# Middle graph layers: bias with the scaled own rows, a high and low part of the relu, a three-pass product, scaling out on ACT

**Profile.** One profiled execution on the slowest core, in us unless ns is written; L12 is line 12 of the kernel. 1 busy time (PEld: TensorE's weight loads), 2 busy tenths in 40 slices (PEclk: granted clock), 3 DMA queues, 4 the chain that ended last, 5 costly groups with the idle time before them and its releaser, 6 DMA issues. The chain is left out here.

```text
span 5059.2 us, 130677 instructions
## 1 busy us (share of the span) xinstructions
PE 4675.5 (92%) x26692; PEld 3817.6 (75%) x26692; DVE 3708.6 (73%) x11356; ACT 2457.3 (49%) x9976; POOL 2256.3 (45%) x3759
## 2 busy tenths in 40 slices
PE   1896777799899998999979999999999998899999
PEld 1332222688788887888868888888888886899999
DVE  5998666777466665666658888888888886677777
ACT  0001333466444433434438888888888885233333
POOL 0564888322276665766654444444444442000000
PEclk9998999899999999999989999999999998899999
DMA  1000212577577776777755555555555553788888
GB/s 26 0 0 27 60 60 58 180 243 241 176 211 211 209 209 177 212 209 211 211 169 175 174 176 176 174 174 175 174 175 176 174 174 104 240 278 280 281 280 261
DMA packets 788408, 875.74 MB, mean 173 GB/s; under 512 B 103448, under 2 KB 656177, under 8 KB 788356
## 3 DMA queue, kind: packets, MB, share of 16 engines
q1 hardware_dynamic: 680436, 746.75, 46.7%
q0 software_dynamic: 56304, 77.18, 6.6%
q10 hardware_dynamic: 51616, 51.26, 3.1%
HBM read 592.60 MB, written 358.90 MB: 188 GB/s over the span
## 5 line engine op out<-in xcount | busy, mean ns | idle before, releaser
L1379 POOL DMA_INDIRECT others<-features,row x782 | 799.7, 1023 | 375.5 <-PE ps_sum L1403 172.4
L1769 ACT ACTIVATE ex<-ps_log,nmx 128x64 f32<-128x64 f32 x3128 | 934.7, 325 | 49.2 <-DVE nmx L1712 1.3
L1464 ACT ACTIVATE hT<-ps_sum,gbT 128x128 f32<-128x128 f32 x1564 | 490.6, 365 | 768.2 <-PE ps_sum L1403 747.1
L1413 PE MATMUL ps_out<-gw_sb,hT 128*128 128x256 f32 x3128 | 805.2, 380 | 0.0
L1643 PE MATMUL ps_tok<-xn,w 128*128 128x257 f32 x3128 | 741.5, 380 | 0.6 <-DVE w L1725 0.6
L1769 ACT ACTIVATION_READ_ACCUMULATOR ex<-ps_log,nmx 128x1 f32 x3128 | 680.9, 218 | 0.0
L1447 DVE TENSOR_SCALAR y<-ps_out,cinv 128x256 f32<-128x256 f32 x782 | 378.4, 484 | 402.6 <-PE ps_out L1413 401.4
L1643 PEld LDWEIGHTS ps_tok<-xn,w 128*128 128x128 f32 x3128 | 593.0, 190 | 84.7 <-DVE w L1725 1.3
L1403 PE MATMUL ps_sum<-pick,others 128*128 128x128 f32 x3128 | 571.5, 278 | 9.7 <-DMA others<-features,row 9.7
L1413 PEld LDWEIGHTS ps_out<-gw_sb,hT 128*128 128x128 f32 x3128 | 535.8, 191 | 40.8 <-issue 0.4
L1592 POOL DMA_INDIRECT others<-features,row x391 | 433.1, 1108 | 177.6 <-POOL row L1309 87.2
(11 more groups left out here) (309 smaller groups left out, 10419.1 us busy)
## 6 DMA issues: line engine op xcount, KB each, us to landing
own<-features SPq DMA_DIRECT2D x1173, 128.0 KB
features<-y SPq DMA_DIRECT2D x782, 128.0 KB
slice_weights<-w SPq DMA_DIRECT2D x391, 256.0 KB, 2.1
o_w<-slice_weights SPq DMA_DIRECT2D x195, 512.0 KB
x_rows<-y SPq DMA_DIRECT2D x391, 128.0 KB
xres<-in_x SPq DMA_DIRECT2D x390, 128.0 KB
o_x<-x_rows SPq DMA_DIRECT2D x195, 256.0 KB
out<-o_o SPq DMA_DIRECT2D x195, 256.0 KB
```

Of the source, the lines that this page charges most:

```text
L1379: nc.gpsimd.indirect_dma_start(out=others[b][:], out_offset=None, in_=source[0:NT * P, :], in_offset=bass.IndirectOffsetOnAxis(ap=row[:, r ...
L1413: last = nc.tensor.matmul(ps_out[b], hT[:, q, f * P:(f + 1) * P], k["w"][:, f, :], start=(f == 0), stop=(f == FC - 1))
L1464: last = nc.scalar.activation(hT[:, q, part], ps_sum[q][:, part], ACT.Relu, bias=k["bT"][:, f:f + 1])
L1769: nc.scalar.activation(ex[:, b, part], ps_log[b][:, part], ACT.Exp, bias=nmx[:, b, h:h + 1], accum_out=tot[:, b, h:h + 1]).then_inc(exp_do ...
```

**Starting point.**

| what | value |
| --- | --- |
| time, median of 3 runs | 5057.7 us (5055.79 to 5058.04) |
| profiled execution, its own time | 5061.21 us |
| profiled execution, its span | 5059.2 us |
| mean granted TensorE clock | 0.98 |
| TensorE matmul (PE) busy | 4675.5 us, 92% |
| TensorE weight load (PEld) busy | 3817.6 us, 75% |
| VectorE (DVE) busy | 3708.6 us, 73% |
| ScalarE (ACT) busy | 2457.3 us, 49% |
| GpSimd (POOL) busy | 2256.3 us, 45% |

**Computes.**

```python
def _gcn_conv(x, W, b, row, col, val, n):
    h = x @ W
    msg = val[:, None] * h[col]
    out = jax.ops.segment_sum(msg, row, num_segments=n)
    return out + b

for W, b in ((W0, b0), (W1, b1), (W2, b2)):
    val = _gcn_norm(row, col, n)
    x = jax.nn.relu(_gcn_conv(x, W, b, row, col, val, n))
```

**Patch.** The bias is added where the own rows are scaled, by one DVE operation with two steps. ACT takes the relu straight from PSUM and rounds it to a high part in fp32r; DVE subtracts that from the relu and leaves a low part. The projection becomes `split_product`, three passes (high with high weights, high with low weights, low with high weights) for each of its two chunks; the weights are split once, at the start. Scaling out goes from DVE to ACT, behind the high part of the next tile. Not shown: all three bias vectors are now loaded spread over the partitions, and none turned (`gbT` is gone).

```diff
@@ -212,8 +212,8 @@
         gw_sb = sb("gw_sb", [P, LAYERS, FC, D])
-        gb_sb = sb("gb_sb", [P, D])
-        gbT = sb("gbT", [P, LAYERS, FC])
+        gw_parts = [sb(f"gw_{part}", [P, LAYERS - 1, FC, D], FP32R) for part in ("high", "low")]
+        gb_sb = sb("gb_sb", [P, LAYERS, D])
         bias_pick = sb("bias_pick", [P, P], FP32R)
         gb_parts = sb("gb_parts", [P, D], FP32R)
         blog_parts = sb("blog_parts", [P, INNER], FP32R)
...
@@ -370,12 +368,15 @@
                         dve.wait_ge(log_done, H + (f + 1) * H)
                         ch.link(nc.vector.tensor_tensor(heads(product[:, f, :]), heads(psW[:]), scale, ALU.mult))
                     ch.link(nc.vector.tensor_tensor(heads(blog[:]), heads(blog[:]), scale, ALU.mult))
+                    later = gw_sb[:, 1:LAYERS, :, :]
+                    ch.link(nc.vector.tensor_copy(gw_parts[0][:], later))
+                    ch.link(nc.vector.tensor_tensor(gw_parts[1][:], later, gw_parts[0][:], ALU.subtract))
...
@@ -988,7 +989,7 @@
                 graph_layer(nc, l, dict(
                     NT=NT, D=D, FC=FC, table=tables[l], after=tables[l + 1], ident=ident, iota=iota,
                     slot_row=slot_row, slot_node=slot_node, slot_dinv=slot_dinv, own_scale=own_scale, cinv=cinv,
-                    w=gw_sb[:, l + 1, :, :], bT=gbT[:, l, :], node_sums=node_sums, overflow_i=overflow_i), sb, ps, sem)
+                    w_parts=[part[:, l, :, :] for part in gw_parts], b=gb_sb[:, l, :], node_sums=node_sums, overflow_i=overflow_i), sb, ps, sem)
             else:
                 last_layer(nc, dict(
                     NT=NT, D=D, FC=FC, H=H, C=C, IC=IC, INNER=INNER, LAST=LAST, table=tables[l], x=x,
...
@@ -1323,7 +1324,7 @@
         others = [sb(f"others{i}", [P, D], c=c) for i in range(G)]
         row = sb("row", [P, RING], I32, c)
         pick = sb("pick", [P, B, P], c=c)
-        hT = sb("hT", [P, B, D], c=c)
+        hT = [sb(f"hT_{part}", [P, B, D], FP32R, c) for part in ("high", "low")]
         y = sb("y", [P, B, D], c=c)
         ps_sum = [ps(f"ps_sum{l}_{i}", [P, D], c=c) for i in range(B)]
         ps_out = [ps(f"ps_out{l}_{i}", [P, D], c=c) for i in range(2)]
...
@@ -1335,7 +1336,8 @@
         own_scaled = sem("own_scaled", c)
         picks = sem("picks_made", c)
         sums = sem("sums_done", c)
-        relu_done = sem("relu_done", c)
+        high_done = sem("high_done", c)
+        low_done = sem("low_done", c)
         outs_done = sem("outs_done", c)
         y_done = sem("y_done", c)
         y_out = [sem(f"y_out{i}", c) for i in range(B)]
...
@@ -1393,7 +1395,7 @@
                     pe.wait_ge(own_scaled, t.n + 1)
                     pe.wait_ge(picks, t.n + 1)
                     if t.reused(B):
-                        pe.wait_ge(relu_done, t.plus(1 - B).n)
+                        pe.wait_ge(low_done, t.plus(1 - B).n)
                     for f in range(FC):
                         part = slice(f * P, (f + 1) * P)
                         nc.tensor.matmul(ps_sum[q][:, part], scaled_own[:, q, part], ident[:], is_transpose=True,
...
@@ -1406,12 +1408,12 @@
                 def project(t):
                     b, q = t.slot(2), t.slot(B)
-                    pe.wait_ge(relu_done, t.n + 1)
+                    pe.wait_ge(low_done, t.n + 1)
                     if t.reused(2):
                         pe.wait_ge(y_done, t.plus(-1).n)
                     for f in range(FC):
-                        last = nc.tensor.matmul(ps_out[b], hT[:, q, f * P:(f + 1) * P], k["w"][:, f, :],
-                                                start=(f == 0), stop=(f == FC - 1))
+                        last = split_product(nc, ps_out[b], [part[:, q, f * P:(f + 1) * P] for part in hT],
+                                             [part[:, f, :] for part in k["w_parts"]], f == 0, f == FC - 1)
                     last.then_inc(outs_done, 1)
                 for t in steps(pe, -2, NT, G, end=NT, ahead=2, buffers=G):
                     at(t, 2, aggregate)
...
@@ -1436,36 +1438,41 @@
                     dve.wait_ge(own_in[b], t.uses(B) * 16 + 16)
                     if t.reused(B):
                         dve.wait_ge(sums, t.plus(1 - B).n)
-                    V.tensor_scalar_mul(scaled_own[:, b, :], own[:, b, :],
-                                        k["own_scale"][:, bass.ds(t.n, 1)]).then_inc(own_scaled, 1)
-
-                def scale_out(t):
-                    b, q = t.slot(2), t.slot(B)
-                    dve.wait_ge(outs_done, t.n + 1)
+                    V.scalar_tensor_tensor(scaled_own[:, b, :], own[:, b, :], k["own_scale"][:, bass.ds(t.n, 1)],
+                                           k["b"], ALU.mult, ALU.add).then_inc(own_scaled, 1)
+
+                def low_part(t):
+                    q = t.slot(B)
+                    dve.wait_ge(high_done, t.n + 1)
                     if t.reused(B):
-                        dve.wait_ge(y_out[q], t.uses(B) * 16)
-                    V.tensor_scalar(y[:, q, :], ps_out[b], k["cinv"][:, bass.ds(t.n, 1)], None,
-                                    ALU.mult).then_inc(y_done, 1)
+                        dve.wait_ge(outs_done, t.plus(1 - B).n)
+                    V.scalar_tensor_tensor(hT[1][:, q, :], ps_sum[q], 0.0, hT[0][:, q, :], ALU.max,
+                                           ALU.subtract).then_inc(low_done, 1)
                 for t in steps(dve, -3, NT, B, end=NT, ahead=3):
                     at(t, 3, pick_others)
+                    at(t, 1, low_part)
                     at(t, 3, scale_own)
-                    at(t, 0, scale_out)
             @block.scalar
             def _(act):
-                def relu(t):
+                def high_part(t):
                     q = t.slot(B)
                     act.wait_ge(sums, t.n + 1)
                     if t.reused(B):
                         act.wait_ge(outs_done, t.plus(1 - B).n)
-                    for f in range(FC):
-                        part = slice(f * P, (f + 1) * P)
-                        last = nc.scalar.activation(hT[:, q, part], ps_sum[q][:, part], ACT.Relu,
-                                                    bias=k["bT"][:, f:f + 1])
-                    last.then_inc(relu_done, 1)
-                for t in steps(act, 0, NT, B):
-                    relu(t)
+                    nc.scalar.activation(hT[0][:, q, :], ps_sum[q], ACT.Relu).then_inc(high_done, 1)
+
+                def scale_out(t):
+                    b, q = t.slot(2), t.slot(B)
+                    act.wait_ge(outs_done, t.n + 1)
+                    if t.reused(B):
+                        act.wait_ge(y_out[q], t.uses(B) * 16)
+                    nc.scalar.activation(y[:, q, :], ps_out[b], ACT.Copy,
+                                         scale=k["cinv"][:, bass.ds(t.n, 1)]).then_inc(y_done, 1)
+                for t in steps(act, -1, NT, B, end=NT, ahead=1):
+                    at(t, 1, high_part)
+                    at(t, 0, scale_out)
 def last_layer(nc, k, sb, ps, sem):
```

More of the change, by code:

```diff
@@ L275, in gnn_ffn @@
                 pairs += [
-                    (gb_sb[:], spread(gb[LAYERS - 1], [[1, D]])),
+                    *((gb_sb[:, l, :], spread(gb[l], [[1, D]])) for l in range(LAYERS)),
                     (wfx_sb[:], W_fx.rearrange("(f p) n -> p f n", p=P)),
@@ L285, in gnn_ffn @@
                 ]
-                LOADS = 16 * (len(pairs) + 1 + LAYERS)
+                LOADS = 16 * (len(pairs) + 1)
                 @block.sync
@@ L292, in _ @@
                     with nc.allow_non_contiguous_dma("small vectors, once"):
-                        for l in range(LAYERS):
-                            sp.dma_start(gbT[:, l, :], gb[l].rearrange("(f p) -> p f", p=P)).then_inc(loaded, 16)
                         sp.dma_start(bx_sb[:], b_x.rearrange("(h c) -> c h", c=C)).then_inc(loaded, 16)
@@ L376, in _ @@
                                                     ident[:, P // 2:P // 2 + 1].to_broadcast([P, P]), ALU.add))
-                    for parts, whole, n in ((gb_parts, gb_sb, D), (blog_parts, blog, INNER)):
-                        ch.link(nc.vector.tensor_copy(high_part[:, 0:n], whole[:]))
+                    for parts, whole, n in ((gb_parts, gb_sb[:, LAYERS - 1, :], D), (blog_parts, blog[:], INNER)):
+                        ch.link(nc.vector.tensor_copy(high_part[:, 0:n], whole))
                         ch.link(nc.vector.tensor_copy(parts[0:P // 2, :], high_part[0:P // 2, 0:n]))
```

**Forecast.** The loop over TensorE, ACT and DVE was to bound the kernel: about 3.4 us for two tiles, 1.70 us a tile against 1.565, so 782 tiles lose about 95 us, plus some 2 us for splitting weights: 5150 us, range 5080 to 5220.

**After the run.** New time over old: 1.032, so slower.

The changed kernel takes 5219.26 us (5219.11 to 5219.54) against 5057.87 us for the kernel before on the same chip: a ratio of 1.032 (95% interval 1.0308 to 1.0332), 161 us slower. The profiled execution has a span of 5217.4 us.

What follows compares the result with a forecast made beforehand.

Steps and rivals of the forecast that it cites:

- the ring: Middle layers, TensorE to ACT to DVE and back: about 3.4 us for two tiles, 1.70 us a tile against 1.565.
- aggregation: TensorE, first matmul of a tile's aggregation to the first of the projection two tiles back: 0.67 us.
- projection until its last end: TensorE, six matmuls starting 0.12 us apart, until the last result: 0.60 + 0.28 = 0.88 us.
- two operations on ACT and two on DVE, overlap taken off: Scaling out 0.47, high part 0.38, low part and scaled own rows about 0.42 us each, less about 0.2.
- hand-overs between engines: Four hand-overs between engines in one pass, estimated at about 0.35 us together.
- The overlap of back-to-back operations: Estimate of about 0.2 us taken off the sum for operations that overlap back to back.
- preparing the weights and biases: At the start: splitting the weights once was to add some 2 us.
- TensorE's own 1.39 us a tile: Middle layers: with the six-matmul projection at 0.72 us, TensorE's own work falls to about 1.39 us a tile.
- The gain without the ring, 135 us: Middle layers: were TensorE's own work still the limit, 782 tiles would gain about 135 us.
- the 4935 us of the rival: Overlap brings the loop below 2.8 us, TensorE limits at 1.39 to 1.42 us a tile; chance of faster 0.14.

**Why the prediction was right, and what it had too small.**

**The main cause.** The change is 161 us slower (5219.3 against 5057.9 us) because it closed a ring through three engines that is longer than two tiles of TensorE's work: the aggregation of a tile, the projection, scaling out and the next high part on ACT, then the low part and the scaled own rows on DVE, which the aggregation two tiles later waits for. It takes 3.51 us on average, 1.753 us a tile, where a tile took 1.565. That this ring is the cause is shown twice: with the own rows scaled ahead of the low part on DVE the kernel took 5065.9 us, and with scaling out moved one step later on ACT 5056.6 us. Neither takes any work away, so the loss did not come from the amount of work on an engine. The Trainium skill, "Trainium Architecture — The Big Picture", section "Inside one NeuronCore", says that each engine runs its own stream and meets the others only through semaphores; the trace shows what follows for a tuned order: TensorE idle 27 us in 200, ended by a wait for DVE, with no engine full.

**The direction and the mechanism: right.** The forecast was 5150 us with a range of 5080 to 5220; the measured 5219.3 lies just within, less than 1 us from its end. It named this ring, edge by edge. That a cut in one member of the ring is worth half per tile was shown on TensorE: with the product of the high part and the low weights left out, 0.23 us a tile less work gave 0.116 us a tile, and 5122.1 us.

**The size: too small.** The forecast loss was 93 us against 161. A small part is arithmetic: the terms of the ring add up to 3.39 us, 1.695 us a tile, 0.13 us over 1.565, and 782 tiles then lose 102 us and not the 95 that were written. The larger part is the length of the ring, measured at 3.51 us. As means of the 143 passes from 1400 to 1900 us in which TensorE waited, against the forecast:

| part of the ring | forecast, us | measured, us |
| --- | --- | --- |
| aggregation | 0.67 | 0.66 |
| projection until its last end | 0.88 | 0.95 |
| two operations on ACT and two on DVE, overlap taken off | 1.49 | 1.57 |
| hand-overs between engines | 0.35 | 0.33 |

Two terms were mis-sized. The six matmuls of the projection were taken to start 0.12 us apart throughout, but the second starts 0.20 us after the first. And scaling the own rows with the bias took 0.476 us where 0.42 was taken from another two-step operation. The overlap of back-to-back operations and the hand-overs were estimates with no row behind them: the overlap, put at 0.2 us, measured 0.18; the hand-overs, of which the ring has three and not four, measured 0.18 us from TensorE to ACT, 0.08 from ACT to DVE and 0.08 from DVE to TensorE. The missing 0.12 us, half of it for each of 782 tiles, is 46 us; with the 102 that makes 148, and the middle layers lost 145.5 us.

Two further terms: preparing the weights and biases cost 3.7 us and not 2, and the last layer took 7.4 us more with unchanged code. The latter was in no sum. It was there in five of the six kernels tried after, within 0.5 us, but in the kernel with two passes the layer was back at 1603.9 us at the same granted clock; what causes it stays open.

**TensorE's own 1.39 us a tile: nearly right.** In the kernel with the own rows ahead of the low part, the 240 tiles from 1400 to 1900 us in which TensorE never waited started 1.42 us apart on average, 0.03 over the forecast.

**The gain without the ring, 135 us, and the 4935 us of the rival: wrong.** The prediction put the gain of the three-pass product at 135 us if TensorE's own work stayed the limit, and 4935 us for the kernel if the ring proved short. Both took TensorE for the only other limit. With the ring cut in either of two places the kernel only came back to where it had been, 1.54 to 1.55 us a tile. GpSimd stood there: four gathers and a copy of their row numbers take 6.02 us of it, 1.505 us a tile, and 1.54 with the mean durations in the kernel with the ring cut on DVE, where GpSimd had 4 us in 500 to spare. It did not show before, because TensorE needed 1.565. Copying row numbers for eight gathers at a time brought the kernel with the ring cut from 5065.9 to 5014.3 us; giving the own rows eight buffers instead, and leaving GpSimd as it was, gave 5075.6 us. So the gain of the three-pass product was hidden twice, behind the ring and behind GpSimd. With both eased the kernel took 43 us less than the kernel before, not 135; what eight row numbers at a time would have done to the kernel before alone is not shown. What holds the tile at 1.481 us in the fastest of these kernels is not shown. With the mean durations there GpSimd needs 1.43 us a tile and TensorE 1.41, so the two nearly meet; TensorE waited for the scaled own rows for 16.4 us in 500, and DVE for the loads of own rows for 74.8.

**A shorter operation that gained little.** With the bias left out and the own rows scaled by the one-step operation of before, the kernel gained 17 us (5201.8 us) where half of 0.13 us a tile would have been 50. The size of the cut was wrong and not the rule of the half: in the passes that TensorE waited for, the one-step operation took 0.437 us on average, only 0.04 us less than the two-step one. It takes 0.34 us, but up to 0.58 us when it begins in the second half of a gather of GpSimd, and then it ends about 0.1 us after the gather.

**What to carry to other kernels.**

When an operation moves to another engine, follow the program order of every engine round until it comes back to where it began, and divide the length by the number of tiles that a pass advances; if that is more than the busiest engine's work per tile, the kernel slows although no engine is full, and changing the order of two operations on one engine can take the loss back (153 of 161 us here). Size each member of the ring from an operation of the same kind and operands, and the first matmul of a group by itself: here the first gap of the projection and the scaling with bias were nearly all of the miss in the ring, while the hand-overs came out as estimated. Before counting a gain on the bottleneck engine, read the pace of the engine behind it where it waits for nobody, as GpSimd's at the start of a layer.

**What the runs showed of the hardware.**

- In the projection, the second of six fp32r matmuls of 128x256 starts 0.20 us after the first, and each further one 0.11 to 0.12 us after the one before; the last end lies 0.95 us after the first start. ACT, when it was waiting, took up the result 0.13 to 0.22 us after that end.
- Scaling the own rows: the two-step operation with two SBUF tensors took 0.474 to 0.542 us in the changed kernel, and 0.476 on average with or without a gather under way. The one-step form in the kernel without bias took 0.34 to 0.35 us, or up to 0.582 us where it began 0.5 to 0.8 us after the start of a gather, and in that case it never ended before the gather did.
- At the start of a layer, where GpSimd waits for no buffer, a gather keeps it 1.0 us busy and the next begins 1.30 us after its start. A copy of four row numbers between two of them makes that 2.08 us: the copy itself takes 0.19 us, and the gather behind it starts only 0.88 us after the copy ends.
- Unchanged code ran 0.5% slower (7.4 us in 1605) in most kernels with the change and not in one of them, at the same clock.
